# Attention, routing and experts in one kernel: the first two stages in another fixed order, with one power of 128x8 a round

## The diff under test

- The steps run batch 0 first (0 to 3), then batch 1; attention of batch 0 begins while batch 1 is still normalised. The loops of the second stage are written out.
- Order of loads: x of batch 0, attention weights, x of batch 1, the rest.
- In the second stage POOL does one power of 128x8 a round (third norm of one step with the second norm of the step after) and then all 8 scatters of a step; the small sums move to DVE, and the rings of rows have 4 buffers in place of 2.
- Attention is computed with tokens on the partitions, the bias as a product with a row of ones; the transposes of its output go. The router takes f32 products, 4 in place of 16 a step. The shared expert takes four f32 products of 512 columns a step (weights stationary), so that its hidden part needs no transposes.
- Centring of the down weights moves from DVE to ACT, one expert a round.
- The pad rows are sent by the SP queue alone, right after the last counts. The results ring `eo` has 12 buffers in place of 4.
- In the last stage the two results are loaded by two queues (SP, ACT), half of the sums of the two go to PE, and the last step is halved.

```diff
 POOL, second stage
-            def attn_step(q, u):
-                if exists(q1):
-                    gp.wait_ge(vpe3_done, num(q1, u1) + 1)
-                    nc.gpsimd.tensor_tensor(rstd3[u1][:], vpe3[u1][:], mhalf[:], ALU.pow).then_inc(ln3_c, 1)
-                if exists(q3):
-                    scatter(q3, u3, 2)
-                    scatter(q3, u3, 3)
-                if exists(q):
-                    wait_apart(gp, sumsq_done, num(q, u) + 1)
-                    norm(sumsq[u][:], 1.0 / P, vpe[u], rstd[u], ln2_c, num(q, u) * 2)
-                if exists(q2):
-                    ready_rows(q2, u2)
-                    scatter(q2, u2, 0)
-                    scatter(q2, u2, 1)
-            steps_lagged(gp, attn_step, 3)
+            def powers(i, lo=0, hi=2):
+                u = i % 2
+                if lo == 0:
+                    gp.wait_ge(vpe3_done, i + 1)
+                    after(gp, xt_done, (i - 1) * G)
+                if hi == 2:
+                    gp.wait_ge(vpe2_done, i + 2)
+                    after(gp, x1_done, i * G)
+                ins = nc.gpsimd.tensor_tensor(rstd[u][:, lo:hi, :], vpe[u][:, lo:hi, :], mhalf[:, lo:hi, :], ALU.pow)
...
+            for i in range(STEPS):
+                if i + 1 < STEPS:
+                    powers(i + 1, hi=2 if i + 2 < STEPS else 1)
+                gp.wait_ge(src_x_done, i + 1)
+                gp.wait_ge(src_done, i + 1)
+                scatter(i)
 DVE, second stage
+            for i in range(1, STEPS):
+                normalise(i)
+                if i + 1 < STEPS:
+                    residual(i + 1)
...
+                choose(i)
+                if i == 1:
+                    xnT_copy(7)
+                else:
+                    hidden(i - 2, 0)
+                places(i)
+                if i + 2 < STEPS:
+                    variance2(i + 2)
+                if i == 1:
+                    head_blocks(1)
+                else:
+                    hidden(i - 2, 1)
+                if i == STEPS - 1:
+                    make_tables()
+                low(i - 1)
 PE, shared expert and attention
-                mm(gu_ps[v][:, :], hi, gu_hi[:, e, :], start=True, stop=False)
-                mm(gu_ps[v][:, :], hi, gu_lo[:, e, :], start=False, stop=False)
-                mm(gu_ps[v][:, :], lo, gu_hi[:, e, :], start=False, stop=True).then_inc(gu_mm, 1)
+                for part, at in ((gate_ps[a], a * P), (up_ps[a], M + a * P)):
+                    last = mm(part[:, :], gu_f[:, E, at:at + P], xT[i % 2][:], start=True, stop=True)
...
+                    last = mm(attn_ps[i][:, n * P:(n + 1) * P], xnT[:, b, at:at + P], A_sb[b][:], start=False, stop=True,
+                              skip_group_check=True)
 third stage, DVE
-                    if not isinstance(r, int) or r >= 6:
-                        dve.wait_ge(res_out[w % 4], stored(*unit_at(j, v - 6)))
-                    nc.vector.tensor_scalar(eo[w % 4][:], y_ps[True][w % 2], rowt[w][:, P + 1:P + 2], None,
+                    nc.vector.tensor_scalar(eo[w][:], y_ps[w % 2], rowt[w][:, P + 1:P + 2], None,
                                             ALU.mult).then_inc(eo_done, 1)
 last stage
+            for s in range(STEPS):
+                sp.dma_start(tiles(first_y, s), res_v[:, 0, s * G:(s + 1) * G, :]).then_inc(y_in[s], 16)
...
+            for s in range(STEPS):
+                act.dma_start(tiles(second_y, s), res_v[:, 1, s * G:(s + 1) * G, :]).then_inc(y_in[s], 16)
```

More of the change, by code:

```diff
@@ L282, in after, with slots @@
                 eng.wait_ge(s, value)
[L284 to L326, removed]
+        def slots(body, lag, eng):
             for v in range(UNROLL):
@@ L362, in _ @@
         @block.sync
         def _(sp):
[L364 to L373, removed]
-                sp.dma_start(ucomp[k:P:K, k + 1:K], halves[:, off:off + K - 1 - k],
-                             allow_slow_non_contiguous=True).then_inc(metric_in, 16)
-                off += K - 1 - k
@@ new lines, in scatter @@
+            def scatter(i):
+                for n in range(G * TOPK):
+                    nc.gpsimd.indirect_dma_start(
+                        rows_d, bass.IndirectOffsetOnAxis(ap=slot[i % SRC][:, n // TOPK, n % TOPK:n % TOPK + 1], axis=0),
+                        src[i % SRC][:, n % TOPK, n // TOPK, :], None).then_inc(rows_out[i % SRC], 16)
+            powers(-1, lo=1)
+            ln1(QS + 2)
+            powers(0, hi=1)
+            powers(0, lo=1)
+            ln1(QS + 3)
+            for i in range(STEPS):
[4 more added lines that the diff above has]
+                scatter(i)
@@ L561, in _ @@
-            for n in range(STEPS):
+                    eo[v][:], None, bounds_check=TOPK * T - 1, oob_is_err=False
+                ).then_inc(res_out[v], 16)
+            slots(store, 0, gp)
+            for n, (s, at, count) in enumerate(units):
                 u = n % 2
@@ new lines, in normalise, with weight_copy @@
+            def normalise(s, first, last):
+                if first == 0:
+                    act.wait_ge(ln1_done, s + 1)
+                    after(act, gram_tr, s - 3)
+                for i in range(first, last):
+                    nc.scalar.activation(xn[s % 4][:, i, :], tile(X, s, i), ACT.Identity, bias=shift1[:, s, i:i + 1],
+                                         scale=rstd1[:, s, i:i + 1]).then_inc(xn_done, 1)
+            def weight_copy(n, dst, of):
+                act.wait_ge(prep_mm, n)
+                nc.scalar.activation(dst[:], of, ACT.Copy).then_inc(prep_sb, 1)
@@ new lines, in LT_copy, with squares @@
+            def LT_copy():
+                act.wait_ge(LT_mm, 1)
+                nc.scalar.activation(LT[:], LT_ps, ACT.Copy).then_inc(LT_sb, 1)
+            def squares(i):
+                act.wait_ge(attn_mm, i + 1)
+                after(act, vpe2_done, i - 1)
+                for n in range(G):
+                    last = nc.scalar.activation(junk[i % 2][:, n, :], attn_ps[i][:, n * P:(n + 1) * P], ACT.Square,
+                                                accum_out=sumsq[i % 2][:, n:n + 1])
+                last.then_inc(sumsq_done, 1)
@@ new lines, in _ @@
+            act.wait_ge(consts, 1)
+            nc.scalar.activation(ones_r[:], ones_row[:], ACT.Copy)
+            for s in range(QS):
+                normalise(s, 0, G)
+            gram_copy(0)
+            weight_copy(1, WT, WT_ps)
+            weight_copy(2, mixT, mixT_ps)
+            chain_copy(0, 1, T1)
+            bias_copy()
+            LT_copy()
+            chain_copy(0, 3, R_sb)
+            weight_copy(4, gwT, gwT_ps)
+            chain_copy(0, 4, A_sb)
+            normalise(4, 0, G)
@@ L701, in row_high @@
+            for i in range(STEPS - 2, STEPS):
+                for a in range(MC):
+                    silu(i, a)
+                ysh_copy(i - 1)
+            ysh_copy(STEPS - 1)
             def row_high(j, v):
@@ new lines, in head_blocks @@
+            def head_blocks(b):
+                dve.wait_ge(chain_mm[b], 2)
+                nc.vector.tensor_tensor(Gm[b][:], chain_ps[b], headmask[:].rearrange("p h k -> p (h k)"),
+                                        ALU.mult).then_inc(chain_sb[b], 1)
+            for n in range(QS):
+                stats1(n)
+            xnT_copy(0)
+            stats1(4)
+            xnT_copy(1)
+            xnT_copy(2)
+            dve.wait_ge(metric_ready, 2)
+            dve.wait_ge(ubigT_mm, 1)
+            nc.vector.tensor_tensor(metric[:], ubigT_ps, udiag[:], ALU.add).then_inc(metric_ready, 1)
@@ new lines, in variance2, with residual @@
+            def variance2(i):
+                dve.wait_ge(sumsq_done, i + 1)
+                if i >= 2:
+                    second_power(i - 2)
+                nc.vector.tensor_scalar(vpe[(i - 1) % 2][:, 1, :], sumsq[i % 2][:], 1.0 / P, EPS, ALU.mult,
+                                        ALU.add).then_inc(vpe2_done, 1)
+            def residual(i):
+                second_power(i)
+                for n in range(G):
+                    nc.vector.scalar_tensor_tensor(
+                        out=tile(x1, i, n), in0=attn_ps[i][:, n * P:(n + 1) * P],
+                        scalar=rstd[(i - 1) % 2][:, 1, n:n + 1], in1=tile(X, i, n), op0=ALU.mult, op1=ALU.add
+                    ).then_inc(x1_done, 1)
+                for n in range(G):
+                    dve.wait_ge(x1_done, i * G + n + 1)
+                    nc.vector.bn_stats(st3[i % 2][:, n, :], tile(x1, i, n)).then_inc(st3_w, 1)
+                for n in range(G):
+                    dve.wait_ge(st3_w, i * G + n + 1)
+                    last = nc.vector.bn_aggr(mv3[i % 2][:, n, :], st3[i % 2][:, n, :])
+                last.then_inc(mv3_done, 1)
+                dve.wait_ge(mv3_done, i + 1)
+                after(dve, rstd3_done, i - 1)
+                nc.vector.tensor_scalar(vpe[i % 2][:, 0, :], mv3[i % 2][:, :, 1], EPS, None, ALU.add).then_inc(vpe3_done, 1)
@@ new lines, in normalise, with choose, link @@
```

(190 more changed lines are left out.)

975 lines of the change are left out of this document (397 added, 578 removed).

## What the kernel has to compute

```python
x = x + LN(attn(LN(x)));  x = x + LN(ffn(LN(x)))
# attn: no softmax, H=16 heads of K=8; metric is symmetric 8x8 a head
proj = einsum('bwc,nck->bnwk', x, proj_nck); pm = einsum('bnwk,nkl->bnwl', proj, metric)
dots = einsum('bnwl,bnvl->bnwv', pm, proj);  out = einsum('bnwv,bnvk->bnwk', dots, proj)
return out(bwc) @ mixer_w.T + mixer_b
# ffn: E=8 experts, top 2, hidden M=256, and one shared expert
logits = xt @ gate_w.T;  _, idx = top_k(logits + beta, 2);  probs = sigmoid(logits[idx])
combined = sum over the two chosen e of probs_e * (silu(xt @ gate_e) * (xt @ up_e)) @ down_e
return combined + (silu(xt @ sg) * (xt @ su)) @ sd
```

## Baseline

| what | us |
|---|---|
| median of 3 runs | 335.72 |
| lowest and highest | 332.36, 335.83 |
| profiled execution | 332.73 |
| its span | 330.9 |
| PE busy | 255.7 (77%) |
| POOL busy | 184.2 (56%) |
| DVE busy | 177.9 (54%) |
| ACT busy | 149.0 (45%) |
| mean granted clock of TensorE | 0.888 |

### Its profile

The page is one execution under the profiler, slowest core; times in us unless marked ns, Lnnn a source line. Parts: engine busy times, 40 slices in busy tenths (PEclk is TensorE's granted clock), DMA queues, the critical chain, the costliest instruction groups (busy, mean ns, idle before and its releaser), DMA issues.

```text
span 330.9 us, 6800 instructions
## 1 busy us (share of the span) xinstructions
PE 255.7 (77%) x1425; PEld 196.8 (59%) x1426; DVE 177.9 (54%) x710; ACT 149.0 (45%) x537; POOL 184.2 (56%) x243
## 2 busy tenths in 40 slices
PE   0886399798978988546179988898898988979860
PEld 0883278577666777434158777776786776864210
DVE  4764498576665776046035554544545545450492
ACT  2875235744447445042035444544445445440370
POOL 5881316888778777707105555464564565553291
PEclk9999659979889798757569999999999999996996
DMA  7790000111101111102142222323223223202972
GB/s 200 242 261 9 0 0 27 42 41 44 50 31 34 49 41 43 57 9 82 58 93 56 78 76 68 78 70 78 65 64 75 62 66 81 58 24 72 316 273 111
DMA packets 28089, 26.34 MB, mean 80 GB/s; under 512 B 6904, under 2 KB 21893, under 8 KB 28066
## 3 DMA queue, kind: packets, MB, share of 16 engines
q1 hardware_dynamic: 20736, 17.07, 18.0%
q0 software_dynamic: 4384, 8.60, 7.8%
q10 hardware_dynamic: 2946, 0.41, 0.7%
HBM read 14.83 MB, written 11.75 MB: 80 GB/s over the span
## 4 chain that ended last, share of the span: by engine, by line
PE 54%; DVE 11%; issue 7%; POOL 7%; ACT 6%; another core or an unknown queue 6%; DMA 5%; SPq 1%; ACTq 1%; POOLq 0%; DVEq 0%
PE bank L1047 14%; PE bank L1031 9%; PE bank L1039 7%; PE bank L1029 7%; PE bank L1030 6%; POOL rstd L505 4%; PE bank L1121 3%; PE bank L1141 2%; DVE hid L793 2%; PE bank L1062 2%; DMA xnT<-expert_results 2%; DMA X<-n_L_attn_in_sequence_bwc 1%; POOL vpe L503 1%; PE bank L1104 1%
## 5 line engine op out<-in xcount | busy, mean ns | idle before, releaser
L554 POOL DMA_INDIRECT expert_results<-eo,rowt x72 | 70.4, 978 | 72.7 <-DVE eo L953 50.9
L523 POOL DMA_INDIRECT expert_rows<-src,slot x64 | 64.3, 1004 | 26.1 <-issue 17.9
L1047 PE MATMUL bank<-down,hidT 128*128 (+1 forms) x416 | 72.1, 300 | 6.4 <-DVE eo L953 2.8
L573 ACT ACTIVATE sgate<-bank 128x256 f32<-128x256 f32 x104 | 40.2, 386 | 67.2 <-PE bank L1031 48.5
L793 DVE TENSOR_TENSOR hid<-sgate,bank 128x256 f32<-128x256 f32 x104 | 43.5, 419 | 49.6 <-ACT sgate L573 27.0
L1047 PEld LDWEIGHTS bank<-down,hidT 128*128 128x128 f32 x416 | 60.0, 208 | 11.2 <-issue 9.9
L1039 PE MATMUL bank<-ident,hid 128*128 128x128 f32 x208 | 43.4, 292 | 22.6 <-DVE hid L793 18.5
L1039 PEld LDWEIGHTS bank<-ident,hid 128*128 128x128 f32 x208 | 26.1, 146 | 42.1 <-DVE hid L793 27.7
L580 ACT ACTIVATE hidT<-bank 128x256 f32<-128x256 f32 x104 | 40.6, 390 | 22.7 <-PE bank L1039 14.5
L953 DVE TENSOR_SCALAR eo<-bank,rowt 128x128 f32<-128x128 f32 x72 | 25.0, 347 | 27.8 <-PE bank L1047 18.0
L1029 PE MATMUL bank<-gu_hi,rh 128*128 x72 | 35.3, 490 | 3.2 <-DVE rl L937 1.7
(11 more groups left out here) (166 smaller groups left out, 449.5 us busy)
## 6 DMA issues: line engine op xcount, KB each, us to landing
rowt<-expert_rows SPq DMA_DIRECT2D x72, 66.0 KB
X<-n_L_attn_in_sequence_bwc SPq DMA_DIRECT2D x8, 256.0 KB, 5.9
X<-expert_results SPq DMA_DIRECT2D x8, 256.0 KB, 6.1
xnT<-expert_results SPq DMA_DIRECT2D x8, 256.0 KB, 6.7
out<-X SPq DMA_DIRECT2D x8, 256.0 KB, 2.5
expert_results<-eo,rowt POOLq DMA_INDIRECT x72
gu_f<-in_L_ffn_gate_proj_w SPq DMA_DIRECT2D x1, 1024.0 KB, 5.7
gu_f<-in_L_ffn_up_proj_w SPq DMA_DIRECT2D x1, 1024.0 KB, 8.7
```

Of the source, the lines that this page charges most:

```text
L523: nc.gpsimd.indirect_dma_start(rows_d, bass.IndirectOffsetOnAxis(ap=slot[u][:, i, k:k + 1], axis=0), src[u][:, k, i, :], None).then_inc(ro ...
L554: nc.gpsimd.indirect_dma_start(res_d, bass.IndirectOffsetOnAxis(ap=rowt[v][:, P:P + 1].bitcast(U32), axis=0), eo[v % 4][:], None, bounds_c ...
L573: nc.scalar.activation(sgate[v][:], gu_ps[v][:, 0:M], ACT.Silu).then_inc(silu_done, 1)
L1047: last = mm(y_ps[own][v], hidT[v][:, a, :], down[:, e, a, :], start=a == 0, stop=a == MC - 1)
```

## Forecast, written ahead of the run

The prediction took POOL to set the second stage's pace; savings of 4 (rounds), 10 (start), 3 (pad rows), 4 (results ring) and 2 us (last stage) sum to 23 us off 335.7. It predicted 312.5 us, between 300 and 325 us.

## Measured

New time over old: 0.9694, so faster.

The changed kernel took 323.52 us (median of 10 runs, 321.07 to 330.45) against 334.89 us before (10 runs); the ratio is 0.9694, 95% interval 0.9643 to 0.9744. Both kernels have some slower executions (up to 330 and 337 us), and the ratio and its interval use the fast ones alone. By the medians the change is faster by 11.4 us, half of what was forecast. The profiled execution took 321.49 us.

The account below looks back on a forecast made before the run.

Parts of the forecast that it names:

- the start of the second stage: Start to first scatter: with batch 0 ahead, first scatter at about 43 us instead of 52.8, 10 us saved.
- I take 12.5: Second stage: a round, paced by POOL's eight scatters and one double-size power, takes 12.5 us instead of 13.1.
- the stretch of the scatters: Second stage, first to last scatter: shorter rounds save about 4 us over seven rounds.
- strongest way to the other side: Second stage: POOL's power and DVE's list form a ring of 16.5 us a round, about 340 us; chance of slower 0.04.
- Pad rows: End of second stage: pad rows sent by SP ahead of the last scatters hide behind these, 3 us saved.
- The ring of results: Third stage: eo waited 7.4 us, most likely on stores holding four buffers; twelve give back perhaps 4 us.
- The last stage: Last stage: two load queues and a halved last step give 2 us.

## Afterwards

### Why the prediction was half right: the direction holds, the size of a round does not

The change was forecast to save 23 us and saved 11.4. What ate the rest is the second stage, where a round, the time from one step of four tiles to the next, became longer instead of shorter: PE's signals came late while POOL scattered rows, and the new order made POOL wait for them within the same round.

**Direction and cause of the gain: right, mis-sized.** The forecast put most of the gain in the start of the second stage: with batch 0 ahead, the first scatter of rows would come at about 43 us in place of 52.8. It came at 37.3 us, 15.5 us earlier instead of 10. This is the main cause of the 11.4 us that the change brought; it is read from the two traces, and no run undid the batch order alone. Attention of step 0 began at 28.9 us before and at 20.2 us after, which is 8.7 us of it; the way from there to the first scatter shrank from 23.9 to 17.1 us.

**The failed step: "I take 12.5" us a round.** The forecast counted POOL's own work, eight scatters of 1.35 us and a power of 1.1 to 2.1 us, and put PE's products off this path. The sizes nearly held: the power of 128x8 took 1.67 us, the scatters follow each other every 1.26 us, and POOL's own work in a round was 11.8 us. But POOL stopped being the limit, and PE stood in the path: the shared expert's products alone took 6.6 us of a round's chain of waits. Over three rounds in the middle a round took 16.2 us (13.6 before), POOL stood idle for 3.5 to 4.9 us of each, and the stretch of the scatters grew from 106.0 to 115.1 us where 4 us less were forecast. The forecast named this as its strongest way to the other side, a fixed-order ring of 16.5 us a round, and gave it a chance of 4%. It priced that ring at about 340 us. The ring came: three of the seven rounds took 16.6 to 17.4 us. But all seven took 15.0 us on average, and the early start still carried the kernel to 323.5 us.

**What makes the ring long.** Part of it is order. With the shared expert's silu and hidden product moved to the start of a round, rounds fell to 13.9 us and the kernel to 312.5 us; with only the places and the variance put ahead of that hidden product, to 14.9 us and 317.5 us. The main cause is that PE's signals come late while POOL's indirect scatters run. After the change the attention products of one round ended at 90.86 us, and ACT, which waited for them, started at 94.58 us, 1.4 us after the last of eight scatters. With the rows written by as many plain DMAs of the same size to fixed places, from the SP queue (which leaves the routing of rows out), and all orders of PE, ACT and DVE kept, no such lateness was left, two of the three rounds took 10.2 us (the first, with the clock at 0.83, 12.7 us) and the kernel 290.4 us, 33 us less. So without late signals the same ring is shorter than the 11.8 us of work that POOL has in a round with scatters, and would not have been the limit. Not all of the 33 us is lateness: in that run POOL has no scatters to do either. By the two traces 25.5 us of it lie between the power before the first scatter and POOL's last power of the stage (31.6 to 125.1 us, against 31.5 to 99.6), 4.4 us between the last power and the first store of results, and 2.6 us behind it. With the same plain DMAs issued by POOL the rounds were 10.2 us again and one run took 297.4 us, so POOL's queue as such does not hold the signals. Whether it is the indirection or the 10 us that eight indirect scatters take was not separated.

**The clock joins in.** While PE waits for the held signals it does nothing, 5.0 us in the round read here, and the shared expert's products then ran for 6.6 us at a mean granted clock of 0.55, mostly the lower level of 1.2 GHz. Without held signals the same eight products took 3.7 us at 1.00, 2.4 GHz. That is 2.9 of the 6 us between a round of 16.2 and one of 10.2 us. The Trainium skill ("TensorE: Matmul & The Clock Gate", "What's actually happening") says that the throttled state is the default and that activity releases it; the two rows agree. The clock also blurs the runs on order: with the gate and up products of the shared expert cut to a quarter of their columns, PE ran two rounds at 0.50 throughout, and they took 13.4 us though no late signal lay in the path of the one that was read.

**Why the kernel before did not pay for the late signals.** They were there too: near the end of its second stage ACT sat idle for 8.2 us before a tanh, until 142.8 us, though the products of its logits had ended at 133.4. But between 60 and 131 us POOL's scatters and powers stood back to back, with 2.6 us of other waits in all, since each step's inputs were made a step ahead. There is a second difference. Until 125 us the kernel before issued its scatters in bursts of four with a power between them, and by the trace's semaphore record PE's signals came at most 2.4 us late, often within 1 us after the end of a burst; in bursts of eight they came up to 4.3 us late, and the 9.4 us fell in a burst of twelve. That slack or short bursts hid the lateness is read from the traces; neither was tried by itself.

**Pad rows: right.** They were forecast to hide behind the last scatters for 3 us. SP issued them from 143.2 to 147.0 us, before the last scatter at 151.5 us, and the way from last scatter to first store shrank by 3.7 us.

**The ring of results: the reading was wrong.** 7.4 us of idle time before the writes of `eo`, put down to no known engine, was read as stores that held a ring of four buffers, worth 4 us. With twelve buffers that time is 7.6 us. With the ring put back to four in the changed kernel it is 7.4 us, and the third stage took 126.1 in place of 125.1 us by the traces. The runs' ratio for that kernel, 0.979 (0.9651 to 0.993), is too wide to place a difference of 1 us. The idle time is rather late signals of PE, which the indirect stores of the third stage bring as well.

**The last stage: wrong, 3 us.** Two load queues and a halved last step were to save 2 us; the stage took 30.0 us instead of 29.0. By the traces two queues issued the 16 loads in 4.1 us where one took 8.4, but from the first issue to the last landing it was 14.8 us against 15.2. So issuing was not what the loads waited for. The way from the last landing to the end grew from 12.6 to 14.0 us; nothing was run on it.

### What to carry to other kernels

When a change takes work off the busiest engine, add up the ring that the new order makes, engine by engine, before counting on the engine's own work: a fixed order in which every engine needs the others within the same round pays for every late signal. Where a wait ends with no engine named, look at what else ran until just then; in the rounds shown here it was a burst of indirect DMAs that landed. If rows must be scattered indirectly, two things are worth a try that no run here tested by itself: consumers of matmul results a step away from the burst, and shorter bursts.

### What the runs showed of the hardware

- While indirect DMAs are issued by POOL, signals that PE's products have ended can come late, and several at once, at the landing of the last of them: in the changed kernel by up to 4.3 us, in the kernel before once by 9.4 us. Not all are late: a product that ended at 87.37 us, in the middle of a burst, was signalled at 87.39. In the changed kernel signals over 0.6 us late stand between 45.8 and 138.0 us and again from 173.8 us on, in the third stage, which stores by indirect DMAs; none stands before the first scatter at 37.3 us. Of 216 signals of DVE and ACT recorded between 37 and 152 us, 214 came within 0.02 us, and two of DVE, at 125.0 us, 0.9 us late. The mechanism below that is open.
- With plain DMAs of the same tiles, from SP or from POOL, all recorded signals of PE in the second stage (95 and 87) came within 0.02 us.
- The profile's ends of matmuls don't show it. The Trainium skill ("Perfetto Trace Analysis", "Tensor Engine Instruction (MATMUL, LD_WEIGHTS)") says that this end is estimated, and that the signal is pushed when PSUM has acknowledged the writes. The trace agrees as far as it goes: an end at 90.86 us and a waiting engine that starts at 94.58 us.
- A power of 128x8 on POOL took 1.67 us and one of 128x4 took 1.04 us: joining two saved 0.4 us.
